# Attention over a 32x32 map in split fp32: the value projection as one 512-column product with z_hi, two 128-position tiles in two stage banks

### What does this kernel compute?

```python
# x: (32, 256, 32, 32); b, c, n = 32, 256, 1024 positions
z = group_norm(x, 16 groups)               # _gn, (b, c, n) after the reshape
q = einsum('oc,bcn->bon', Wq, z) + bq
k = einsum('oc,bcn->bon', Wk, z) + bk
v = einsum('oc,bcn->bon', Wv, z) + bv
rel = (rel_h + rel_w).reshape(c, n)
logits = einsum('bci,bcj->bij', q, k) + einsum('cp,bcj->bpj', rel, q)
out = einsum('bcj,bij->bci', v, softmax(logits, axis=-1))
return x + out
```

### Which lines change?

High and low parts of Wv lie side by side in one tile. For each position tile and each k, one matmul of 512 columns multiplies `z_hi` by both, and one of 256 columns adds `z_lo` by the high part to the left half. The bank then holds high result left and low result right, so it holds one position tile. There are eight v uses per batch in the place of four, two in each v step. ScalarE copies the left half to `v_hi`; VectorE subtracts that from the left half (`v_mid`) and then adds the right half (`v_lo`), two instructions for each tile. In the steps 7 of the middle batches VectorE reads the mean's bank directly behind the row maximum, ahead of `pt_lo`.

```diff
-MIDDLE = {0: [("u", 2)], 1: [("u", 3), ("var", 1)], 2: [("v", 0)], 3: [("v", 1)],
-          4: [("v", 2)], 5: [("u", 0)], 6: [("u", 1)], 7: [("mean", 2), ("v", 3)]}
+V = [[("v", 2 * c), ("v", 2 * c + 1)] for c in range(4)]
+MIDDLE = {0: [("u", 2)], 1: [("u", 3), ("var", 1)], 2: V[0], 3: V[1],
+          4: V[2], 5: [("u", 0)], 6: [("u", 1)], 7: [("mean", 2)] + V[3]}
...
-        wvt_hi = sb("wvt_hi", [P, KC, C], F32R)
-        wvt_lo = sb("wvt_lo", [P, KC, C], F32R)
+        wvt = sb("wvt", [P, KC, 2, C], F32R)
+        wvt_hi, wvt_lo = wvt[:, :, 0], wvt[:, :, 1]
+        v_mid = sb("v_mid", [P, 2, C])
...
             def v_chunk(b, z, c, part_of):
...
-                for j in range(2):
-                    dst = bank_of(("v", c), part_of)[:, j * C:(j + 1) * C]
-                    pos = slice((2 * c + j) * P, (2 * c + j + 1) * P)
-                    for k in range(KC):
-                        pe.matmul(dst, z_hi[:, z, k, pos], wvt_hi[:, k, :], start=(k == 0), stop=False)
-                        pe.matmul(dst, z_hi[:, z, k, pos], wvt_lo[:, k, :], start=False, stop=False)
-                        mm = pe.matmul(dst, z_lo[:, z, k, pos], wvt_hi[:, k, :], start=False, stop=(k == KC - 1))
+                bank = bank_of(("v", c), part_of)
+                pos = slice(c * P, (c + 1) * P)
+                for k in range(KC):
+                    pe.matmul(bank[:], z_hi[:, z, k, pos], wvt[:, k].rearrange("p h c -> p (h c)"), start=(k == 0), stop=False)
+                    mm = pe.matmul(bank[:, 0:C], z_lo[:, z, k, pos], wvt[:, k, 0, :], start=False, stop=(k == KC - 1))
                 mm.then_inc(v_mm, 1)
...
             def value_product(b, s, part_of):
                 if s == 6:
-                    pe.wait_ge(stage_read, stage_use(b, ("v", 2), part_of) + 1)
+                    pe.wait_ge(stage_read, stage_use(b, ("v", 5), part_of) + 1)
...
             def v_high(b, c, part_of):
-                act.wait_ge(v_mm, b * 4 + c + 1)
+                act.wait_ge(v_mm, b * T + c + 1)
                 if part_of != "first":
-                    act.wait_ge(pv_done, b * 8 - 3 + c)
-                act.activation(v_hi[:, 2 * c:2 * c + 2, :].rearrange("p j c -> p (j c)"),
-                               bank_of(("v", c), part_of)[:], ACT.Copy).then_inc(v_hi_done, 1)
+                    act.wait_ge(pv_done, b * 8 - 3 + c // 2)
+                act.activation(v_hi[:, c, :], bank_of(("v", c), part_of)[:, 0:C], ACT.Copy).then_inc(v_hi_done, 1)
...
+            def v_between(b, c, part_of):
+                dve.wait_ge(v_hi_done, b * T + c + 1)
+                dve.tensor_tensor(v_mid[:, c % 2, :], bank_of(("v", c), part_of)[:, 0:C], v_hi[:, c, :].bitcast(F32),
+                                  ALU.subtract).then_inc(v_mid_done, 1)
+
             def v_low(b, c, part_of):
-                dve.wait_ge(v_hi_done, b * 4 + c + 1)
-                at = slice(2 * c, 2 * c + 2)
-                dve.tensor_tensor(v_lo[:, at, :].rearrange("p j c -> p (j c)"), bank_of(("v", c), part_of)[:],
-                                  v_hi[:, at, :].rearrange("p j c -> p (j c)").bitcast(F32), ALU.subtract).then_inc(stage_read, 1)
+                dve.wait_ge(v_mid_done, b * T + c + 1)
+                dve.tensor_tensor(v_lo[:, c, :], bank_of(("v", c), part_of)[:, C:], v_mid[:, c % 2, :], ALU.add).then_inc(stage_read, 1)
...
-                    elif kind == "v":
+                    elif kind == "v" and c % 2 == 0:
+                        v_between(b, c, part_of)
+                        v_between(b, c + 1, part_of)
                         v_low(b, c, part_of)
+                        v_low(b, c + 1, part_of)
...
             def batch(b, z, part_of="middle"):
                 for s in range(STEPS):
                     row_max(b, s)
+                    if s == 7 and further:
+                        read_mean(b, 2, part_of)
                     turned_low(b, s)
                     invert(b, s)
...
                     if s == 7 and further:
-                        read_mean(b, 2, part_of)
                         centre(b, 2, z, 0, part_of)
```

More of the change, by code:

```diff
@@ L20 @@
 AHEAD = [("mean", 0), ("var", 0), ("u", 0), ("u", 1), ("mean", 1)]
-MIDDLE = {0: [("u", 2)], 1: [("u", 3), ("var", 1)], 2: [("v", 0)], 3: [("v", 1)],
-          4: [("v", 2)], 5: [("u", 0)], 6: [("u", 1)], 7: [("mean", 2), ("v", 3)]}
-SLOTS = {"first": {0: [], 1: [("var", 1), ("u", 2)], 2: [("u", 3)], 3: [("v", 0)], 4: [("v", 1)],
-                   5: [("u", 0), ("v", 2)], 6: [("u", 1)], 7: [("mean", 2), ("v", 3)]},
+V = [[("v", 2 * c), ("v", 2 * c + 1)] for c in range(4)]
+MIDDLE = {0: [("u", 2)], 1: [("u", 3), ("var", 1)], 2: V[0], 3: V[1],
+          4: V[2], 5: [("u", 0)], 6: [("u", 1)], 7: [("mean", 2)] + V[3]}
+SLOTS = {"first": {0: [], 1: [("var", 1), ("u", 2)], 2: [("u", 3)], 3: V[0], 4: V[1],
+                   5: [("u", 0)] + V[2], 6: [("u", 1)], 7: [("mean", 2)] + V[3]},
          "middle": MIDDLE,
-         "late": {**MIDDLE, 7: [("v", 3)]},
-         "last": {0: [("u", 2)], 1: [("u", 3)], 2: [("v", 0)], 3: [("v", 1)], 4: [("v", 2)], 5: [], 6: [], 7: [("v", 3)]}}
+         "late": {**MIDDLE, 7: V[3]},
+         "last": {0: [("u", 2)], 1: [("u", 3)], 2: V[0], 3: V[1], 4: V[2], 5: [], 6: [], 7: V[3]}}
 def in_order(slots):
@@ L164, in attention_block @@
         v_hi_done = sem("v_hi_done")
+        v_mid_done = sem("v_mid_done")
         scores_ready = sem("scores_ready")
@@ L396, in value_product @@
                 if s == 1:
-                    pe.wait_ge(stage_read, stage_use(b - 1, ("v", 3), "last") + 1 if part_of == "tail" else stage_use(b, ("u", 2), part_of))
+                    pe.wait_ge(stage_read, stage_use(b - 1, ("v", 7), "last") + 1 if part_of == "tail" else stage_use(b, ("u", 2), part_of))
                 if s == 2:
@@ L483, in prepare_high @@
                 act.wait_ge(prep_mm, 3)
-                act.activation(whole(wvt_hi[:]), sums[:, 0, :], ACT.Copy).then_inc(prep_hi, 1)
+                act.activation(wvt_hi, sums[:, 0, :].rearrange("p (k c) -> p k c", k=KC), ACT.Copy).then_inc(prep_hi, 1)
             def square(nb, z, k):
@@ L614, in prepare_low @@
                 dve.wait_ge(prep_hi, n + 1)
-                dve.tensor_tensor(whole(dst_lo[:]), src, whole(dst_hi[:]).bitcast(F32), ALU.subtract).then_inc(prep_read, 1)
+                dve.tensor_tensor(dst_lo, src, dst_hi.bitcast(F32), ALU.subtract).then_inc(prep_read, 1)
             relq = sums[:, 1, P:P + KC * (H + W)].rearrange("p (k x) -> p k x", k=KC)
@@ L762, in first_batch @@
                         sum_squares(1, 1)
-                        prepare_low(1, wvt_lo, wvt_hi, sums[:, 0, :])
+                        prepare_low(1, wvt_lo, wvt_hi, sums[:, 0, :].rearrange("p (k c) -> p k c", k=KC))
                         for m in range(KC):
@@ L817, in _ @@
             read_var(0, 0, "ahead")
-            prepare_low(0, at_lo, at_hi, scores[0][:, 0:HALF])
+            prepare_low(0, whole(at_lo[:]), whole(at_hi[:]), scores[0][:, 0:HALF])
             prepare_bias()
```

### What did one profiled run look like?

How to read it: one execution, slowest core, us unless ns; L and a number is a source line. 1 busy time by engine, 2 the same in 40 slices (tenths; PEclk the granted TensorE clock), 3 DMA queues, 4 the chain that set the end, 5 groups by cost and what they waited for, 6 DMA issues and landing times.

```text
span 1809.5 us, 25253 instructions
## 1 busy us (share of the span) xinstructions
PE 1785.5 (99%) x8660; PEld 1508.3 (83%) x8660; DVE 1490.2 (82%) x1623; ACT 1120.4 (62%) x1411; POOL 555.5 (31%) x287
## 2 busy tenths in 40 slices
PE   6899999999999999999999999999999999999999
PEld 5788888888888888888888888888888888888888
DVE  7788888888888888888888888888888888888866
ACT  4566666656666666666566666666665666666654
POOL 2233332333323333323333233333233332333310
PEclk8999999999999999999999999999999999999999
DMA  2545455554465454545544655545555445545445
GB/s 68 137 128 137 117 141 128 144 145 125 108 150 139 128 136 117 141 129 145 144 125 108 150 138 128 136 118 140 129 144 144 125 108 151 138 128 138 118 117 128
DMA packets 121061, 236.06 MB, mean 130 GB/s; under 512 B 14032, under 2 KB 14800, under 8 KB 121040
## 3 DMA queue, kind: packets, MB, share of 16 engines
q1 hardware_dynamic: 119952, 235.19, 51.1%
q10 hardware_dynamic: 1088, 0.59, 0.1%
HBM read 67.96 MB, written 33.55 MB: 56 GB/s over the span
## 4 chain that ended last, share of the span: by engine, by line
PE 97%; DVE 2%; ACT 1%; DMA 0%; issue 0%; DVEq 0%; ACTq 0%
PE scores L384 38%; PE sums L406 13%; PE sums L408 13%; PE sums L407 13%; PE stage L367 3%; PE stage L369 3%; PE stage L368 3%; PE stage L352 3%; PE stage L354 3%; PE stage L353 3%; PE stage L337 1%; ACT probs L531 0%; DVE neg_max L714 0%; DVE front L655 0%; PE scores L438 0%; PE scores L440 0%
## 5 line engine op out<-in xcount | busy, mean ns | idle before, releaser
L714 DVE TENSOR_REDUCE neg_max<-scores 128x1 f32<-128x1024 f32 x256 | 312.9, 1222 | 153.3 <-PE scores L384 150.7
L699 DVE TENSOR_TENSOR pt_lo<-pt_raw,pt_hi 128x1024 fp32r<-128x1024 f32 x252 | 381.1, 1512 | 38.5 <-ACT pt_hi L524 35.9
L889 POOL TENSOR_TENSOR u_lo<-u_sum,u_hi 128x512 fp32r<-128x512 f32 x124 | 160.6, 1295 | 773.5 <-ACT u_hi L504 773.5
L406 PE MATMUL sums<-pt_hi,v_hi 128*128 128x512 f32 x1008 | 392.4, 389 | 0.8 <-DVE pt_lo L699 0.7
L408 PE MATMUL sums<-pt_hi,v_lo 128*128 128x512 f32 x1008 | 392.2, 389 | 0.0
L407 PE MATMUL sums<-pt_lo,v_hi 128*128 128x512 f32 x1008 | 392.2, 389 | 0.0
L709 DVE STREAM_TRANSPOSE blocks<-probs 128x1024 f32<-128x1024 f32 x256 | 317.6, 1240 | 90.3 <-ACT probs L537 88.5
L531 ACT ACTIVATE probs<-scores,neg_max 128x1024 f32<-128x1024 f32 x256 | 284.3, 1110 | 145.5 <-DVE neg_max L714 143.4
L537 ACT ACTIVATE probs<-probs,row_inv 128x1024 f32<-128x1024 f32 x256 | 295.2, 1153 | 126.7 <-DVE row_inv L719 126.7
L384 PE MATMUL scores<-z_hi,u_hi 128*128 128x512 f32 x1024 | 320.8, 395 | 0.8 <-DVE u_lo L685 0.8
L384 PE MATMUL scores<-z_lo,u_hi 128*128 128x512 f32 x1024 | 317.0, 390 | 0.0
(11 more groups left out here) (65 smaller groups left out, 2275.6 us busy)
## 6 DMA issues: line engine op xcount, KB each, us to landing
pt_raw<-blocks SPq DMA_DIRECT2D x512, 256.0 KB, 4.7
resid<-in_x SPq DMA_DIRECT2D x64, 512.0 KB, 5.5
out<-resid SPq DMA_DIRECT2D x63, 512.0 KB, 5.2
front<-in_x SPq DMA_DIRECT2D x31, 1024.0 KB, 8.0
front<-in_x SPq DMA_DIRECT2D x2, 512.0 KB, 3.6
out<-resid SPq DMA_DIRECT2D x4, 128.0 KB, 2.0
wq_sb<-in_L_conv_Wq ACTq DMA_DIRECT2D x1, 256.0 KB, 3.3
wk_sb<-in_L_conv_Wk ACTq DMA_DIRECT2D x1, 256.0 KB, 4.3
```

The lines of the kernel that those rows point to most:

```text
L406: pe.matmul(sums[:, c, :], v_hi[:, t, w], pt_hi[:, slot, j, :], start=(t == 0), stop=False)
L699: dve.tensor_tensor(lo, of_tiles(pt_raw[:, h], 2 * quarter), hi.bitcast(F32), ALU.subtract).then_inc(pt_lo_done, 1)
L714: dve.tensor_reduce(neg_max[:, s % 2:s % 2 + 1], scores[s % 2][:], AX.X, ALU.max, negate=True).then_inc(max_done, 1)
L889: pool.tensor_tensor(u_lo[:, m, at], u_sum[:, c % 2, :], u_hi[:, m, at].bitcast(F32), ALU.subtract).then_inc(u_ready, 1)
```

### How long did it take before?

| what | value |
|---|---|
| median of three runs | 1812.57 us |
| the profiled execution | 1811.35 us, span 1809.5 us |
| TensorE matmul busy | 1785.5 us (99%), 8660 matmuls |
| VectorE busy | 1490.2 us (82%), 1623 instructions |
| ScalarE busy | 1120.4 us (62%) |
| GpSimd busy | 555.5 us (31%) |
| mean granted clock of TensorE | 0.994 of full speed |
| chain of work that ended last | TensorE 97%, VectorE 2%, ScalarE 1% |
| VectorE idle before the row maximum (L714), for scores | 150.7 us in 256 |
| GpSimd `z_lo` (L882), 128x1024 | 2390 ns each, 31 of them |

### What was predicted before the run?

The prediction took TensorE to bound the kernel: 1812.6 us, less 6.8 us for the cheaper v product, plus 1 us for small stalls at the banks, gives 1806.8 us, with a range from 1803 to 1818 us.

### Faster or slower?

Run time went up by 2.9%.

| | before | after |
|---|---|---|
| median | 1813.24 us (4 runs) | 1865.26 us (4 runs, 1863.41 to 1867.03) |
| span of the profiled execution | 1809.5 us | 1864.8 us |
| one batch (VectorE's transposes of batches 2 to 28) | 55.28 us | 56.98 us |
| chain that ended last | TensorE 97% | TensorE 60%, VectorE 26%, ScalarE 7% |

The ratio is 1.0288, with a 95% interval from 1.0270 to 1.0305: slower by about 52 us. The batch's length is the start of the first transpose of a late batch less that of an early one, divided by the batches between. It grew by 1.70 us.

A forecast was written before the change was run, and what follows sets the result against it.

The forecast's parts named there:

- TensorE bounds the kernel, so only the distance from start to start counts: Where the change acts, TensorE's matmuls follow without a gap; the chain of waits is 97% TensorE.
- The product saves 0.026 us a tile, 6.8 us in all: TensorE's v matmuls: 0.694 us in place of 0.720 us for each of 256 tiles, wholly on the path.
- the 0.227 us taken for them: TensorE's v products: time put down for each matmul of 512 columns, from twelve between 924.53 and 927.25.
- The four v instructions take 0.40 us each, 122 us more in all: VectorE: 1.6 us for four against 653 ns per pair, 0.95 us more in each of 128 pairs.
- VectorE goes to 89% busy: VectorE's busy share over the kernel: from 82% to about 89% through the added v instructions.
- VectorE falls behind by about a microsecond and catches up, and 1 us in all is enough for stalls at the banks: VectorE lags in steps 2, 3, 4 and 7, then catches up; small bank stalls were allowed 1 us in all.
- The idle time before the row maxima: VectorE: 150.7 us of waiting for scores, cited beside the added v work.
- The previous pair is read about a microsecond before TensorE wants the banks: Both v banks, now taken by a pair: the previous pair should be read about a microsecond before TensorE wants them.
- The strongest way to the other side: Step 4 lag delays z_hi, then z_lo before the u product: 0.5 us in some 30 batches, 15 us, giving 1821 us.

### Why was the prediction wrong?

**The main cause.** The time was foretold as 1806.8 us and came out as 1865.26 us. The second v tile of step 2 takes the bank that the variance had, and VectorE reads the variance only in step 2 itself, behind `pt_lo` and the reciprocal. TensorE waited there in 29 batches, and lost 1.47 us in the one whose matmuls were followed. VectorE was late because the change reads the mean's bank in step 7 directly behind the row maximum: it idled 1.62 us for the mean's product, and its centring then ran while GpSimd centred the other half and took 3.11 in the place of 1.22 us. With the mean read put back behind the reciprocal, and all else of the change kept, the kernel took 1812.31 us, a ratio to before of 0.9996 (0.9986 to 1.0006), against 1865.26 us. With GpSimd's centring cut to 16 columns and the early read kept it took 1814.56 us: without the slow centring the lateness nearly fits into TensorE's slack. So the overlap is a needed part; that the idle time is one too was not shown by itself. The early read put into the kernel before alone cost nothing (1812.40 us), although VectorE took 22.12 us from the mean read to the variance read there: the v chunk of step 2 asks for no bank that is read so late. The changed kernel with one VectorE instruction left out for each v tile took 22.17 us for the same stretch, just as late, and still 1843.93 us. So the bank that step 2 asks for decides whether the lateness costs anything.

**TensorE bounds the kernel, so only the distance from start to start counts: this premise held before the change and not after.** Before, the chain that ended last was 97% TensorE. After, the path passes from TensorE to VectorE in step 7 and back in step 2, and is 60% TensorE.

**The product saves 0.026 us a tile, 6.8 us in all: right sign, mis-sized.** In the loop without stalls a batch took 55.15 in the place of 55.28 us, 0.13 us for 8 tiles, 0.016 us each, an estimate of about 4 us in all. The steps from a 512-column matmul to a 256-column one of the v products were 0.239 us on average over a batch, against the 0.227 us taken for them. Even this is not seen whole in the time: the two kernels without stalls in the loop (the mean read put back, and that with the variance read moved ahead) took 1812.3 and 1812.1 us, 1.3 and 1.5 us below the 1813.58 us of the kernel before beside them, with intervals that include no change. With the mean read put back, VectorE's 16th transpose started 2.1 us later than before (136.17 against 134.10 us), and the first batch has waits of its own at the v banks:

```profile
PE stage L372 <- DVE v_lo L698: 4.3, 1, 4.3
...
PE stage L372 <- DVE u_sum L680: 2.7, 1, 2.7
```

(the waits of the kernel with the mean read put back; the kernel before had no idle time ahead of its v matmuls). That these hold back the rest of the gain was not tried by itself.

**The four v instructions take 0.40 us each, 122 us more in all: right for each, too much for the sum.** They took 0.396 and 0.407 us (mean). The forecast that VectorE goes to 89% busy missed: it went to 85%. Four of them back to back overlap, so that they kept VectorE busy for 1.46 us and not for 1.6, and added 103 us in the place of 122 us; and the kernel got longer. In the two kernels without stalls VectorE was 87% and 88% busy. The early mean read also moved a slow overlap: the collision with GpSimd left `pt_lo` (mean 1512 to 1295 ns, 55 us less) for the centring (1225 to 2830 ns, 55 us more). That swap is nothing in the sum of busy time and much in place: `pt_lo` of step 3 had slack behind it, the centring of step 7 had not.

**VectorE falls behind by about a microsecond and catches up, and 1 us in all is enough for stalls at the banks: this is the step that failed.** It summed the v instructions only and put the moved mean read at nothing. That line put an idle wait of 1.62 us and a centring of 3.11 us into a list that is worked through in order, and VectorE did not catch up before the variance read. In the place of 1 us in all, the stalls cost 1.83 us in every batch (56.98 against 55.15 us), some 53 us. The idle time before the row maxima did not help, as it lies elsewhere: in the batch shown VectorE waited for scores in steps 4 to 7, and not once between the mean read and the variance read. With one v instruction a tile, 2.9 us less VectorE work in a batch, the kernel still took 1843.93 us.

**The previous pair is read about a microsecond before TensorE wants the banks: it was read earlier still, and is the wrong use to look at.** In the changed kernel the reads of the pair of step 2 ended at 962.72 us, and the v product of step 3 began at 965.29. In step 2 the bank's earlier user is the variance, not a v tile.

**The strongest way to the other side (the lag reaches GpSimd's z_lo and stalls the u product of step 5): wrong place for this change, but real.** In the changed kernel that wait is 0.7 us once. With the variance read moved ahead, so that TensorE no longer waited for it in step 2, the kernel took 1837.09 us, and there the u product waited for z_lo 30 times and lost 0.49 us in the batch looked at. The lateness finds the next outlet.

### What carries over to other kernels?

When a rotation of buffers gets more uses, list for each use which engine reads its predecessor and at which place of that engine's program; the use whose predecessor is read only in the same step is the first to suspect. An early read in an in-order engine's list costs the idle time before it and whatever the shift makes it collide with, so price moved lines as well as new ones. If a stall is fixed where it shows, look for where the lateness goes: here 28 of 52 us came back with the variance read moved ahead, where the stall showed, and all of it with the mean read put back, where the lateness began.

### What did the runs show of the hardware?

VectorE's centring of 128x1024 with two inputs took 1207 ns (median) when GpSimd's instruction beside it was short, and 3107 ns (median) when GpSimd had begun its own of 1024 columns shortly before: in the batch shown from 937.28 to 940.39 us, where GpSimd ended at 939.31. It behaves as if it had waited for GpSimd's end and then run for 1.08 us. `pt_lo`, which had started at 936.07, ahead of GpSimd's 936.24, kept its 1.22 us. With the mean read put back, VectorE's centring started at 907.17, ahead of GpSimd's at 907.21, and took 1.22 us, and GpSimd's took 3.20 us. The Trainium skill, "SBUF — State Buffer", section "SBUF: two separate sides", describes VectorE and GpSimd as sharing a pair of ports under an exclusive lock that the first to start keeps for its whole instruction, where the VectorE instruction has two inputs in SBUF and GpSimd's reads SBUF; with that rule the traces agree, all three times. The same page, section "Who interferes with whom", leaves VectorE instructions with at most one SBUF input, outside the modes that use two ports, out of it; the v instructions from PSUM, with the other input from SBUF, took 0.74 us for two beside a running GpSimd instruction, against 0.73 us for the two at 942.11, when GpSimd was idle, which agrees. VectorE in the changed kernel:

```profile
961.98 0.74 DVE L698 TENSOR_TENSOR v_lo<-stage,v_mid 128x256 fp32r<-128x256 f32 x2
```

They start at 961.98, and GpSimd's scaling of the next batch runs from 962.01 for 5.24 us, beside all of the second and all but the start of the first.
